# Node sums in SBUF, added by VectorE and moved by SyncE, instead of a scatter-add to HBM; beta added on GpSimd

## The edit

`node_sum` becomes an SBUF tile of 50 blocks of 128 nodes. SyncE copies the two blocks that a group's window touches into `part_sum`; VectorE adds the group's sum from PSUM to both, each multiplied by a 0/1 column that says which rows are meant (the selection matrix now places each destination at its row modulo 128); SyncE copies the two blocks back, before it fetches those of the next group. The copy on ScalarE and the scatter on GpSimd go, and TensorE waits for VectorE's addition. x is loaded straight into `node_sum`, a part during the table, the rest in the first quads. The normalizations read and write `node_sum` in place, and all additions of beta are GpSimd's, behind its last gather.

```diff
-        win_sum = sb("win_sum", [P, 2, H])
-        n_sum = sb("n_sum", [P, NS, NR, H])
+        node_sum = sb("node_sum", [P, NB, H])
+        part_sum = sb("part_sum", [P, 2, H])
...
+                for g in range(WINS):                                   # SyncE
+                    k = sp.value_load(sum_block[0:1, g:g + 1], min_val=0, max_val=NB - 2)
...
+                        sp.wait_ge(part_stored, ps * (16 * WINS) + 16 * g)
+                    sp.dma_start(part_sum[:], node_sum[:, bass.ds(k, 2), :]).then_inc(part_loaded, 16)
+                    if g + 3 < WINS:
+                        sp.wait_ge(ea_lo_done, ps * QUADS + (g + 2) * QPG)
+                        load_ea(g + 3, (g + 3) % 2, n=min(QPG, QUADS - (g + 3) * QPG))
...
+                    sp.wait_ge(sum_added, ps * WINS + (g + 1))
+                    sp.dma_start(node_sum[:, bass.ds(k, 2), :], part_sum[:]).then_inc(part_stored, 16)
...
-                    copy_sum(q - QPG, ...)                              # ScalarE
...
-                    pe.wait_ge(sum_copied, ps * WINS + (b * 2 + (i // QPG - 1)))
+                    pe.wait_ge(sum_added, ps * WINS + (b * 2 + (i // QPG - 1)))
...
+            def add_sum(q, gc, g):                                      # VectorE
+                dve.wait_ge(seg_done, q + 1)
+                dve.wait_ge(part_loaded, gc * 16 + 16)
+                for i in range(2):
+                    last = nc.vector.scalar_tensor_tensor(out=part_sum[:, i, :], in0=ps_sum, scalar=sum_rows[:, i, bass.ds(g, 1)],
+                                                          in1=part_sum[:, i, :], op0=ALU.mult, op1=ALU.add)
+                last.then_inc(sum_added, 1)
             def dve_cycle(ps, b, i, n=RING, last=False):
...
                     msg_low(q - 2)
+                if n >= RING - 1 and i % QPG == QPG - 1:
+                    g = b * 2 + (i // QPG - 1)
+                    add_sum(q - QPG, ps * WINS + g, g)
...
+                nc.vector.scalar_tensor_tensor(out=in_range, in0=dst_rel[:], scalar=0.0, in1=dst_row[:],
+                                               op0=ALU.is_ge, op1=ALU.mult).then_inc(rel_step, 1)
+                nc.vector.scalar_tensor_tensor(out=dst_rel[:], in0=dst_rel[:], scalar=float(WIN), in1=in_range,
+                                               op0=ALU.is_lt, op1=ALU.mult)
...
-            for c in range(AHEAD):
-                add_beta(c)
-            skewed([(moments, 0), (beta_ahead, 0), (middle, 1), ...
+            dve.wait_ge(part_stored, (more + 1) * (16 * WINS))
+            skewed([(moments, 0), (middle, 1), ...
...
-                nc.gpsimd.indirect_dma_start(
-                    node_sum, bass.IndirectOffsetOnAxis(ap=sum_idx[:, g:g + 1], axis=0), win_sum[:, g % 2], None,
-                    compute_op=ALU.add).then_inc(sum_added, 16)
...
+            for c in range(NC):                                         # GpSimd, behind the gathers
+                add_beta(c)
```

More of the change, by code:

```diff
@@ L50 @@
 NR = 3
-NS = 8
-TS = NS
+TS = 8
 NCHUNKS = N // (P * NR)
@@ L113, in gnn_program @@
         win_clip = sb("win_clip", [P, WINS])
-        sum_idx = sb("sum_idx", [P, WINS], I32)
+        base_i = sb("base_i", [P, WINS], I32)
+        base_low = sb("base_low", [P, WINS])
+        sum_rows = sb("sum_rows", [P, 2, WINS])
+        sum_block = sb("sum_block", [P, WINS], I32)
+        dst_row = sb("dst_row", [P, TILES])
         span_max = sb("span_max", [P, 1])
@@ L122, in gnn_program @@
         ea_lo = sb("ea_lo", [P, 2, 2 * P], F32R)
+        with ExitStack() as tables:
+            tab_out = tables.enter_context(nc.sbuf_tensor("tab_out", [P, TS, 2 * H], F32))
+            wtab_raw = tables.enter_context(nc.sbuf_tensor("wtab_raw", [P, 2, 2 * H], F32))
+            wtab_hi = tables.enter_context(nc.sbuf_tensor("wtab_hi", [P, 2, 2 * H], F32R))
+            wtab_lo = tables.enter_context(nc.sbuf_tensor("wtab_lo", [P, 2, 2 * H], F32R))
+            bias_tab = tables.enter_context(nc.sbuf_tensor("bias_tab", [P, 2 * H], F32))
+            iota_row = tables.enter_context(nc.sbuf_tensor("iota_row", [P, WIN], F32))
         h_hi = sb("h_hi", [P, 2, 2, 2, 2 * P], F32R)
@@ L185, in gnn_program @@
         node_sum_set = sem("node_sum_set")
+        part_loaded = sem("part_loaded")
+        part_stored = sem("part_stored")
+        sync_waited = sem("sync_waited")
         ea_loaded = [sem(f"ea_loaded{i}") for i in range(2)]
@@ L210, in gnn_program @@
         pass_open = sem("pass_open")
-        n_loaded = [sem(f"n_loaded{i}") for i in range(NS)]
         n_x_loaded = [sem(f"n_x_loaded{i}") for i in range(NC)]
@@ L224, in gnn_program @@
         n_applied = sem("n_applied")
-        n_stored = [sem(f"n_stored{i}") for i in range(NS)]
+        n_stored = sem("n_stored")
         xT_v = xT.rearrange("(c p) n -> p c n", c=2)
@@ L231, in gnn_program @@
         STATS_AT = (10, 20, 24)
+        SUM_EARLY, SUM_STEP = 4, 4
+        SUM_LATE = range(SUM_EARLY * XC, N // P, SUM_STEP)
+        SUM_LOADS = SUM_EARLY + len(SUM_LATE) + 2
         def x_rows(c):
-            if c < NS:
+            if c < NXC:
                 return n_x[:, c]
-            i, half = (TAIL + (c - NS) // 2) % RING, (c - NS) % 2
-            return n_x_late[:, i, half * NR * H:(half + 1) * NR * H].rearrange("p (r h) -> p r h", h=H)
+            if c < NCHUNKS:
+                i, at = (TAIL + (c - NXC) // 2) % RING, (c - NXC) % 2 * NR * H
+                return n_x_late[:, i, at:at + NR * H].rearrange("p (r h) -> p r h", h=H)
+            i, at = (TAIL + RING - 1) % RING, 2 * NR * H
+            return n_x_late[:, i, at:at + H].rearrange("p (r h) -> p r h", h=H)
         def skewed(steps):
@@ L308, in _, with sum_start, sum_start_rest @@
                 sp.dma_start(b2_b[:, t, :], b2[None, :].to_broadcast([P, H])).then_inc(consts_loaded, 16)
[L310 to L319, removed]
+            def sum_start(first, last):
+                whole = min(last, N // P)
+                sp.dma_start(node_sum[:, first:whole, :], x[first * P:whole * P, :].rearrange("(k p) f -> p k f", p=P)).then_inc(
+                    node_sum_set, 16)
+            def sum_start_rest():
+                rest, split = N // P * P, NREST // 16 * 16
+                sp.wait_ge(consts_set, 1)
+                sp.dma_start(node_sum[0:split, N // P, :], x[rest:rest + split, :]).then_inc(node_sum_set, 16)
+                sp.dma_start(node_sum[split:NREST, N // P, :], x[rest + split:N, :]).then_inc(node_sum_set, 16)
             for t in range(NT):
@@ L329, in _ @@
                                  xT_v[:, :, (c + 2) * XN:(c + 2) * XN + n]).then_inc(x_loaded[c % 2], 16)
-                if tt == 5 and c + 1 < XCHUNKS:
-                    sum_start(c + 1)
+                if tt == 5 and c < SUM_EARLY:
+                    sum_start(c * XC, (c + 1) * XC)
                 sp.wait_ge(table_biased, t + 1)
@@ L337, in _, with load_ea, load_x, load_x_late @@
             sp.dma_start(beta_b[:], beta[None, :].to_broadcast([P, H])).then_inc(scales_loaded, 16)
+            def load_ea(g, h, n=QPG):
+                for a in range(2):
+                    sp.dma_start(ea_raw[a * DE:(a + 1) * DE, h, 0:n],
+                                 eaT[g * QPG:g * QPG + n, :, a * 2 * P:(a + 1) * 2 * P].rearrange(
+                                     "q d e -> d q e")).then_inc(ea_loaded[h], 16)
+            def load_x(c):
+                for rows, R, at in norm_parts(c):
+                    sp.dma_start(x_rows(c)[rows, 0:R, :], x[at, :].rearrange("(r p) f -> p r f", r=R)).then_inc(n_x_loaded[c], 16)
+            def load_x_late(ps, j):
+                sp.wait_ge(h_ready, ps * QUADS + (QUADS - RING + 1 + j))
+                waited()
+                sp.wait_ge(g_seeded, ps * QUADS + (QUADS - RING + 1 + j))
+                for c in range(NXC + 2 * j, NXC + 2 * j + 2):
+                    load_x(c)
+                if j == RING - 1:
+                    load_x(NC - 1)
+            def waited():
+                sp.sem_inc(sync_waited, 1)
+            for h in range(2):
+                load_ea(h, h)
+            for k, first in enumerate(SUM_LATE):
+                if k:
+                    sp.wait_ge(h_ready, k)
+                sum_start(first, first + SUM_STEP)
+            sum_start_rest()
             more = passes(sp)
@@ new lines, in _ @@
+                sp.wait_ge(windows_set, ps + 1)
+                sp.wait_ge(node_sum_set, 16 * SUM_LOADS)
+                waited()
+                for g in range(WINS):
+                    k = sp.value_load(sum_block[0:1, g:g + 1], min_val=0, max_val=NB - 2)
+                    if g == 0:
+                        sp.wait_ge(ea_lo_done, ps * QUADS + QPG)
+                        load_ea(2, 0)
+                    else:
+                        sp.wait_ge(part_stored, ps * (16 * WINS) + 16 * g)
+                        waited()
+                    sp.dma_start(part_sum[:], node_sum[:, bass.ds(k, 2), :]).then_inc(part_loaded, 16)
```

(113 more changed lines are left out.)

71 lines of the change are left out of this document (27 added, 44 removed).

## What the kernel has to compute

```python
ei   = concat([x[src], edge_attr], -1)
core = relu(ei @ W1 + b1) @ W2 + b2
gate = sigmoid(ei @ Wg + bg)
agg  = segment_sum(gate * core, dst, num_segments=6250)
y    = layernorm(agg + x) * gamma + beta
out  = layernorm(x + y)          # no scale, no shift
```

## Where the time went without the edit

| | before |
|---|---|
| median of 3 runs (lowest to highest) | 1455.62 us (1454.17 to 1461.52) |
| the profiled execution's own time, and its span | 1455.73 us, 1453.7 us |
| busy share TensorE / VectorE / ScalarE / GpSimd | 92% / 79% / 79% / 69% |
| chain that ended last: TensorE / VectorE / DMA / ScalarE | 90% / 5% / 3% / 1% |
| mean granted TensorE clock | 0.964 of full speed |

### Profiler output for the unedited kernel

One profiled execution on the slowest core, in us unless ns is written; L12 is line 12 of the kernel. 1 busy time (PEld: TensorE's weight loads), 2 busy tenths in 40 slices (PEclk: granted clock), 3 DMA queues, 4 the chain that ended last, 5 costly groups with the idle time before them and its releaser, 6 DMA issues.

```text
span 1453.7 us, 55031 instructions
## 1 busy us (share of the span) xinstructions
PE 1332.6 (92%) x21772; PEld 1313.9 (90%) x21772; DVE 1151.3 (79%) x2066; ACT 1143.4 (79%) x1721; POOL 1004.7 (69%) x912
## 2 busy tenths in 40 slices
PE   5969999999999999999999999999999999999500
PEld 4759999999999999999999999999999999999500
DVE  3537888888888888888888888888888888888897
ACT  2118888888888888888888888888888888888478
POOL 1447777777777777777777777777777777777100
PEclk9989999999999999999999999999999999999855
DMA  8987777777777777777777777777777777778544
GB/s 283 350 269 218 202 204 203 202 202 202 203 203 204 204 203 203 203 203 203 202 203 204 204 203 203 203 202 203 204 204 203 203 203 202 203 204 280 156 152 147
DMA packets 125304, 303.56 MB, mean 209 GB/s; under 512 B 19010, under 2 KB 57372, under 8 KB 125153
## 3 DMA queue, kind: packets, MB, share of 16 engines
q0 software_dynamic: 76640, 227.34, 57.8%
q1 hardware_dynamic: 48337, 75.53, 16.1%
q10 hardware_dynamic: 288, 0.26, 0.1%
HBM read 274.48 MB, written 34.97 MB: 213 GB/s over the span
## 4 chain that ended last, share of the span: by engine, by line
PE 90%; DVE 5%; DMA 3%; ACT 1%; issue 0%; POOL 0%; SPq 0%; DVEq 0%; ACTq 0%; POOLq 0%
PE ps_cb L663 42%; PE ps_sb L655 14%; PE ps_hb L647 11%; PE ps_gb L650 9%; PE ps_hb L637 7%; PE ps_hb L563 4%; DVE n_sum L947 1%; DVE n_sum L934 1%; DVE n_bn L910 1%; PE ps_cb L613 1%; DMA node_table<-n_sum 1%; DMA x_raw<-in_xT 1%; DMA node_sum<-win_sum,sum_idx 1%; DMA gat<-node_table,src_idx 0%; DVE n_x_late L979 0%
## 5 line engine op out<-in xcount | busy, mean ns | idle before, releaser
L1010 POOL DMA_INDIRECT gat<-node_table,src_idx x832 | 866.5, 1042 | 269.0 <-issue 251.7
L663 PE MATMUL ps_cb<-w_hi,h_hi 64*128 64x256 f32 x3264 | 501.6, 297 | 0.0
L663 PE MATMUL ps_cb<-w_hi,h_lo 64*128 64x256 f32 x3264 | 476.8, 282 | 0.0
L663 PE MATMUL ps_cb<-w_lo,h_hi 64*128 64x256 f32 x3264 | 470.5, 278 | 0.0
L655 PE MATMUL ps_sb<-m_hi,sel 64*128 64x256 f32 x1632 | 424.9, 291 | 0.0
L819 DVE TENSOR_TENSOR msg<-ps_cb,gate 128x512 f32<-128x512 f32 x416 | 267.9, 686 | 181.3 <-PE ps_cb L663 176.9
L655 PE MATMUL ps_sb<-m_lo,sel 64*128 64x256 f32 x1632 | 404.2, 278 | 0.0
L430 ACT ACTIVATE ps_cb<-b_b 128x512 f32<-128x512 f32 x416 | 248.7, 598 | 168.1 <-DVE msg L819 167.1
L663 PEld LDWEIGHTS ps_cb<-w_lo,h_hi 64*128 64x128 f32 x3264 | 317.4, 185 | 0.0
L663 PEld LDWEIGHTS ps_cb<-w_hi,h_lo 64*128 64x128 f32 x3264 | 317.0, 185 | 0.3
L850 DVE SCALAR_TENSOR_TENSOR h_lo<-ps_hb,h_hi 128x512 fp32r<-128x512 f32 x416 | 283.8, 685 | 41.4 <-ACT h_hi L435 37.5
(11 more groups left out here) (107 smaller groups left out, 2883.9 us busy)
## 6 DMA issues: line engine op xcount, KB each, us to landing
ea_raw<-in_eaT SPq DMA_DIRECT2D x138, 192.0 KB
gat<-node_table,src_idx POOLq DMA_INDIRECT x832
node_table<-n_sum SPq DMA_DIRECT2D x49, 256.0 KB, 6.7
n_sum<-node_sum SPq DMA_DIRECT2D x16, 384.0 KB, 3.7
out<-n_sum SPq DMA_DIRECT2D x16, 384.0 KB, 2.3
x_raw<-in_xT SPq DMA_DIRECT2D x6, 896.0 KB, 10.2
node_sum<-in_x SPq DMA_DIRECT2D x6, 896.0 KB
n_x<-in_x SPq DMA_DIRECT2D x8, 384.0 KB, 8.0
```

What stands on the lines that cost most here:

```text
L663: return nc.tensor.matmul(ps_c[:, bank * 2 + t, :], a[rows, p, bank, c, t * P:(t + 1) * P], w[rows, c, :], start=False, stop=(k == 11 and ...
L1010: nc.gpsimd.indirect_dma_start(gat[:, i, t, :], None, node_table, bass.IndirectOffsetOnAxis(ap=src_idx[:, col:col + 1], axis=0)).then_inc( ...
```

## A guess before measuring

The prediction took TensorE to bound the quads, with the change hanging on VectorE's gap at a group's end. Its terms, +3.5 - 1 - 4.5 - 1, gave about -3 us: 1452.5 us, range 1441 to 1469 us.

## Timing with the edit

New time over old: 1.0091, so slower.

| | before | after |
|---|---|---|
| median (lowest to highest), 6 runs each, same chips | 1457.57 us (1454.17 to 1461.52) | 1470.99 us (1467.08 to 1473.46) |
| ratio, with its 95% interval | | 1.0091 (1.0072 to 1.011) |
| the profiled execution's own time, and its span | 1455.73 us, 1453.7 us | 1467.68 us, 1465.9 us |
| busy share TensorE / VectorE / ScalarE / GpSimd | 92% / 79% / 79% / 69% | 91% / 81% / 77% / 69% |

The account below looks back on a forecast made before the run.

Parts of the forecast that it names:

- the loop: Cycles over the quads: VectorE's addition just fits its gap, but TensorE waits 0.05 us in each of 69 groups, +3.5 us.
- beta's move to GpSimd: Last stage: five additions of beta of 0.86 us leave VectorE's chain for GpSimd, which has long issued its gathers, -4.5 us.
- the start: Table and first quads: less copying of x, more index work on VectorE, later second load of edge features, together -1 us.
- the last store: Before the first moments: serial store, load, addition and store replace two serial scatters and a load, gaining 1 us.
- gap of 0.9 us: VectorE's gap at a group's end, expected once m_lo's wait for ScalarE's copy goes; the addition of about 0.8 us fits.
- The other side: Loop: addition ends 0.2 us after TensorE could go on, all 69 groups, +14 us, 1463 us; slower by over 0.5%: chance 0.26.

## Afterwards

### Why the prediction was wrong: stalls outside the loop

**The outcome.** I had forecast 1452.5 us and no change; it took 1470.99 us, 0.9% more, outside the range. The main cause is not the loop, where I looked for it, but stalls that happen once, of two kinds: GpSimd's tensor operations hold VectorE's up, in the table and where it now adds beta, and SyncE, which issues in program order, issues urgent transfers behind ones that could wait. Three terms of my sum failed: beta's move to GpSimd (forecast -4.5 us, measured +1.3), the start (-1, +7.2) and the last store (-1, +2.6). With the loop (+3.5, +1.2) the stages add up to 12.3 us, the difference of the two profiled spans (12.2) within rounding. With beta's addition cut to one of 256 columns, the loads of x reordered, and the index work moved away from GpSimd's operations, the kernel took 0.996 of the time before (0.9939 to 0.998) where the change alone took 1.0091; 4.3 us of its lead over the kernel before, in the last stage, come with the additions of beta that it leaves out.

**The loop.** I had said that the addition on VectorE takes 0.8 us, just fits into its gap of 0.9 us, and costs 3.5 us over all groups. It took 0.87 us and left 0.15 us; 194 quads, about 65 groups, took 1170.6 us instead of 1169.4, or 0.02 us a group where I had put 0.05. The mechanism was right and the term too large.

**Beta on GpSimd, the step whose mechanism failed: -4.5 us expected, +1.3 measured.** I counted -4.5 us because GpSimd "has long issued its gathers", and took its additions as free for VectorE. Idle it was, but not free. The last stage gained 2.8 us and not 4.5, since additions of beta still ran there and stretched the first center-and-scale from about 1.2 to 2.75 us. Seven quads near the end lost 4.1 us, because four additions of beta (8.39 us on GpSimd) stretched VectorE's `m_lo` (a subtraction within SBUF) from 1.23 to 2.86 us and `ea_hi` (a cast within SBUF) from 0.28 to 1.73. With one column in place of 256 these quads took 40.7 us, as before the change (40.6), and the ratio was 1.0065 (1.0046 to 1.0083). The operations that suffered in these quads are those with two SBUF inputs and casts within SBUF; those that read PSUM did not. The Trainium skill, SBUF — State Buffer, Who interferes with whom, says that VectorE and GpSimd share a pair of SBUF ports as an exclusive lock: a VectorE instruction with two SBUF inputs contends with a GpSimd instruction that reads SBUF, and one with at most one SBUF input outside the two-port modes does not. The trace agrees: `m_lo`, with two SBUF inputs, took 2.86 us; `msg`, with one input in PSUM and one in SBUF, 1.27 us in the same cycle. A sign stood in the trace of the kernel before: at its start a subtraction of one column took 1.89 us while a GpSimd subtraction (`x_lo`) ran, against 0.16 us where none did.

**The start: -1 us expected, +7.2 measured.** This is the largest miss. I put less copying against more index work and a later load of edge features, without rows, and had no term for a meeting of engines or for what stands ahead in SyncE's queue. The table built at the start ended 3.1 us later, with 4.75 us of index work in its middle (VectorE's operations that make block and row numbers), 2.91 us of them one cast that ended with GpSimd's `x_lo`. With that work behind the table and the statistics on VectorE two tiles later, the table ended at 88.8 us instead of 93.6 and the ratio was 1.004 (1.0023 to 1.0056). That size is partly chance: it hangs on which operation meets which `x_lo`. With the index work moved alone, the table still ended at 94.0 us, since another cast took 3.11 us under an `x_lo`; with all edits together it ended at 94.2 us, since one subtraction met an `x_lo` and took 3.87 us. The quads after the table lost 4.1 us: VectorE waited 2.83 us for edge features that SyncE issued behind late loads of x. With all of x loaded during the table that wait went, and these quads took 36.5 us instead of 40.4.

**The last store: -1 us expected, +2.6 measured.** I had the right transfers in series, a store, a load, the addition and a store, but counted nothing ahead of the last store in SyncE's queue. It took 7.07 us behind five chunks of x. With these issued behind it, it took 2.35 us and the moments began after 9.9 us instead of 15.5; yet the ratio stayed at 1.009 (1.007 to 1.0109), since the additions of beta then met more of the normalization, two groups of operations of about 1.2 us took 4.37 and 4.27 us, and the last stage grew by 4.8 us.

**The other side.** I had named a slower outcome of 1463 us by a stall of 0.2 us in all groups, +14 us for the loop. That mechanism did not occur: the loop lost 1.2 us. That my sum for it came nearer to the result is luck.

**What stays open.** The profiled execution after, 1467.68 us, is one of the quicker of a kernel that takes 1467 to 1473 us; which `x_lo` met which operation in the others isn't known. How the 0.9% divides between the two kinds is known only roughly, as most intervals of the single edits overlap with that of the change and each stage is read from one execution. A kernel with the whole addition of beta and none of the collisions was not tried, so whether the change can be made to pay is open.

### What to carry to other kernels

An idle engine is not a free one: before moving elementwise work to GpSimd, look at which of VectorE's operations run at that time with two SBUF inputs or as casts within SBUF, and whether they are on the path. When a queue gets a new duty inside a loop, list all that it issues in order around the loop's two ends, as a transfer that could wait delays there one that can't. And where a change leaves the loop alone, account for the span stage by stage: here 0.9% lay in four places that the shares of busy time did not show.

### What the runs showed of the hardware

- A VectorE operation with two SBUF inputs, or a cast of 70 columns or more within SBUF, that began while GpSimd's `x_lo` of about 4 us ran, ended with it or after it in all these traces: a cast of 70 columns took 2.91 us instead of 0.19, and a subtraction of one column 3.87 us instead of 0.16. A cast of one column kept its 0.15 us under the same `x_lo` as the 2.91 us, and an operation that reads PSUM its usual time under GpSimd's additions (`msg`, 1.27 us).
- One GpSimd addition of 128x768 took about 2.1 us where VectorE's operations came between (8.39 us for four), and 1.82 us alone; VectorE took 0.86 us.
- A store of two blocks of 128 KB from SBUF to SBUF landed after 2.35 us with no load issued just ahead of it, and after 7.07 us behind five chunks of x.
